# A two-layer transformer megakernel: a new order of the second layer's attention tasks, with its PSUM banks dealt out anew

## What was changed

All five tables of phase C get new times, and so do the tables of the D tasks that run at its end. `BANK` deals the three shared banks out anew: `v` goes from the third to the second, `Y1a` from the third to the first, `PR` from the first to the third. The MLP's output banks, the waits on the phase before, and the wait of `D T` follow from that.

```diff
-                obank = [banks[6], banks[7]] if l1 else [banks[7], banks[5]]
+                obank = [banks[6 if l1 else 7], banks[5]]
...
-                T_PE = {"T": 8.873, "k": 15.427, "q": 23.777, "S0": 31.014, "S1": 33.045, "S2": 34.555, "v": 35.681,
-                        "S3": 38.01, "S4": 40.744, "S5": 42.439, "S6": 44.188, "ST0": 45.464, "S7": 45.969,
-                        "ST1": 46.179, "ST2": 47.881, "AV0": 49.547, "ST3": 49.794, "ST4": 53.848, "ST5": 56.473,
-                        "AV1": 57.182, "ST6": 58.258, "ST7": 59.568, "AV2": 60.441, "AV3": 62.162, "Y1a": 63.046,
-                        "Y1b": 67.583, "Y2": 68.314, "PR": 75.354}
...
+                T_PE = {"T": 0, "k": 3.171, "q": 4.373, "S0": 19.088, "S1": 19.694, "S2": 21.148, "S3": 23.761,
+                        "S4": 26.526, "v": 29.019, "S5": 29.878, "S6": 31.795, "S7": 33.388, "ST0": 33.515,
+                        "ST1": 34.831, "ST2": 35.618, "ST3": 37.006, "AV0": 38.861, "ST4": 38.968, "AV1": 40.04,
+                        "ST5": 40.806, "ST6": 45.369, "AV2": 45.992, "ST7": 46.841, "Y1a": 47.81, "AV3": 49.831,
+                        "Y1b": 51.439, "Y2": 58.994, "PR": 64.436}
...
-                BANK = {"T": 1, "q": 2, "k": 1, "v": 2, "Y1a": 2, "Y1b": 0, "Y2": 0, "PR": 0}
...
+                NEXT_PE = {"D T": 525.5, "D up0": 537, "D up1": 539, "D T1": 543, "D up2": 545.9, "D up3": 546.1,
+                           "D down0": 549.5, "D down1": 550.5, "D down2": 555.1}
...
+                BANK = {"T": 1, "q": 2, "k": 1, "v": 1, "Y1a": 0, "Y1b": 0, "Y2": 0, "PR": 2}
...
-                        if b.reg is None and (name, b.off) == ("v", 0):
+                        if b.reg is None and (name, b.off) == ("q", 1):
                             prev.e_res.wait(eng, Seq(None, NB - 2))
-                        if b.reg is None and (name, b.off) == ("Y1b", 0):
+                        if b.reg is None and (name, b.off) == ("Y1a", 0):
                             prev.e_res.wait(eng, LAST)
 
                     def d_T(b):
-                        e_lok.wait(eng, LAST)
+                        e_vev.wait(eng, LAST)
                         heads["D"].norm.transpose(eng, FIRST, heads["D"].head_bank)
```

More of the change, by code:

```diff
@@ new lines, in phase_l1_attention @@
+                T_ACT = {"hi_h": 0.241, "hi_k": 2.777, "hi_q": 9.243, "vout": 30.915, "exp0": 32.929, "exp1": 34.026,
+                         "exp2": 34.134, "exp3": 37.344, "exp4": 37.846, "Y0": 41.298, "exp5": 41.594, "exp6": 45.637,
+                         "exp7": 47.998, "Y1": 49.607, "hi_y": 59.775}
+                T_DVE = {"stats": 0, "lo_h0": 8.113, "lo_h1": 10.119, "lo_k0": 18.404, "lo_k1": 20.073, "lo_q0": 22.107,
[3 rows of a table added]
+                T_POOL = {"root": 0, "xhat": 6.184, "xb": 63.091, "lo_y": 72.501, "res": 75.638}
@@ new lines, in phase_l1_attention @@
+                T_SP = {"z0": 10.144, "k0": 10.534, "z1": 15.855, "q0": 19.984, "k1": 21.242, "q1": 24.11, "md0": 30.969,
+                        "md1": 38.408, "gates": 55.676}
+                NEXT_PE = {"D T": 525.5, "D up0": 537, "D up1": 539, "D T1": 543, "D up2": 545.9, "D up3": 546.1,
+                           "D down0": 549.5, "D down1": 550.5, "D down2": 555.1}
+                NEXT_ACT = {"D hi": 527.5, "D w2 hi0": 535.1, "D w2 hi1": 536.1, "D w2 hi2": 537.1, "D w2 hi3": 540,
+                            "D gelu0": 544.1, "D gelu1": 544.2, "D hi1": 544.5, "D gelu2": 545.7, "D gelu3": 546.5}
@@ new lines, in phase_l1_attention @@
+                NEXT_DVE = {"D stats": 516, "D xhat": 521, "D lo": 535, "D stats1": 535.01, "D xhat1": 541.8,
+                            "D lo1": 544.6, "D split0": 552.1, "D split1": 553, "D split2": 560.6, "D split3": 560.7}
+                NEXT_POOL = {"D root": 517, "D root1": 535, "D w2 lo0": 543.4, "D w2 lo1": 543.5, "D w2 lo2": 543.8,
+                             "D w2 lo3": 543.9, "D xb": 569}
+                NEXT_SP = {"D w2": 532, "D gates": 553, "D gates1": 554}
+                BANK = {"T": 1, "q": 2, "k": 1, "v": 1, "Y1a": 0, "Y1b": 0, "Y2": 0, "PR": 2}
```

## The computation

```python
shift_msa, scale_msa, gate_msa, shift_mlp, scale_mlp, gate_mlp = split(silu(c) @ w_ada + b_ada, 6)
x_mod = _ln(x) * (1 + scale_msa) + shift_msa
k, q, v = split(x_mod @ w_qkv, 3)                     # 16 heads x 16 channels
w = softmax(einsum('bqhc,bkhc->bhqk', q / 16, k))     # 16 x 256 x 256 for each sequence
y = einsum('bhqk,bkhc->bqhc', w, v)
x = x + gate_msa * (y @ w_proj + b_proj)
h = gelu((_ln(x) * (1 + scale_mlp) + shift_mlp) @ w_mlp1 + b_mlp1)
x = x + gate_mlp * (h @ w_mlp2 + b_mlp2)
```

## Baseline

| | before |
|---|---|
| time, median of 3 runs | 1647.88 us (1646.03 to 1648.76) |
| profiled execution, its own time | 1646.03 us |
| its span in the profile | 1644.2 us |
| PE (TensorE) busy | 1607.7 us (98%) |
| DVE (VectorE) busy | 1272.3 us (77%) |
| ACT (ScalarE) busy | 848.5 us (52%) |
| share of the chain that ended last | PE 92%, DVE 4%, ACT 1%, issue 1% |

### Its profile

One profiled execution on the slowest core, in us unless ns is written; L12 is line 12 of the kernel. 1 busy time (PEld: TensorE's weight loads), 2 busy tenths in 40 slices (PEclk: granted clock), 3 DMA queues, 4 the chain that ended last, 5 costly groups with the idle time before them and its releaser, 6 DMA issues.

```text
span 1644.2 us, 42675 instructions
## 1 busy us (share of the span) xinstructions
PE 1607.7 (98%) x14558; PEld 1444.3 (88%) x14558; DVE 1272.3 (77%) x2891; ACT 848.5 (52%) x1696; POOL 485.5 (30%) x638
## 2 busy tenths in 40 slices
PE   7999999999999999899999999999998999999998
PEld 7999999999999999677777777777767999999998
DVE  5788887676666777888888888888885777777775
ACT  3666664333333344666776677667764333333332
POOL 2333321122121222233433343334324221212211
PEclk9999999999999999999999999999999999999999
DMA  6600001000000001333333333323330111111111
GB/s 182 201 20 19 19 17 54 5 1 1 0 0 0 0 2 44 97 111 101 105 103 114 98 103 104 114 96 106 103 113 33 40 51 40 38 51 38 46 43 39
DMA packets 103422, 100.67 MB, mean 61 GB/s; under 512 B 18657, under 2 KB 93857, under 8 KB 103345
## 3 DMA queue, kind: packets, MB, share of 16 engines
q1 hardware_dynamic: 103184, 99.61, 19.4%
q0 software_dynamic: 160, 0.04, 0.1%
HBM read 38.62 MB, written 8.55 MB: 29 GB/s over the span
## 4 chain that ended last, share of the span: by engine, by line
PE 92%; DVE 4%; ACT 1%; issue 1%; DMA 0%; DVEq 0%; ACTq 0%; SPq 0%; POOL 0%
PE bank L207 64%; PE bank L1534 7%; PE bank L1516 7%; PE bank L1502 5%; PE bank L329 3%; PE bank L1544 2%; DVE B_g_lo L982 1%; PE bank L1552 1%; PE bank L696 1%; DVE C_negmax L1670 1%; PE bank L400 1%; PE bank L189 1%; DMA A_w_film<-in_L_cond_film_w 0%; DVE B_g_hi L980 0%; ACT B_g L971 0%
## 5 line engine op out<-in xcount | busy, mean ns | idle before, releaser
L1670 DVE TENSOR_REDUCE C_negmax<-bank 128x4 f32<-128x1024 f32 x256 | 313.2, 1223 | 51.1 <-PE bank L1502 47.5
L1615 ACT ACTIVATE C_probs<-bank 128x1024 f32<-128x1024 f32 x256 | 262.4, 1025 | 160.5 <-PE bank L1516 160.3
L296 POOL TENSOR_TENSOR m_rstd<-m_var,neghalf 128x2 f32<-128x2 f32 x64 | 52.3, 818 | 585.1 <-DVE m_var L287 300.4
L971 ACT ACTIVATE B_g<-bank,B_bias 128x256 f32<-128x256 f32 x256 | 107.4, 471 | 218.2 <-PE bank L207 212.4
L971 ACT ACTIVATE D_g<-bank,D_bias 128x256 f32<-128x256 f32 x256 | 107.3, 470 | 217.5 <-PE bank L207 217.5
L207 PE MATMUL bank<-B_wt_w_hi,B_g_lo 128*128 128x256 f32 x512 | 146.6, 286 | 4.2 <-DVE B_g_lo L982 3.9
L207 PE MATMUL bank<-D_wt_w_hi,D_g_lo 128*128 128x256 f32 x512 | 146.7, 287 | 2.6 <-DVE D_g_lo L982 1.8
L207 PE MATMUL bank<-m_h_hi,B_wt_w_lo 128*128 128x256 f32 x512 | 147.2, 288 | 0.0
L207 PE MATMUL bank<-m_h_hi,D_wt_w_lo 128*128 128x256 f32 x512 | 146.9, 287 | 0.0
L1516 PEld LDWEIGHTS bank<-C_qs,C_kx 64*128 64x128 f32 x1024 | 78.0, 186 | 76.9 <-ACT C_probs L1615 44.1
L207 PE MATMUL bank<-D_wt_w_lo,D_g_hi 128*128 128x256 f32 x512 | 144.6, 282 | 0.0
(11 more groups left out here) (248 smaller groups left out, 4934.4 us busy)
## 6 DMA issues: line engine op xcount, KB each, us to landing
C_qs<-C_q_hi SPq DMA_DIRECT2D x128, 128.0 KB
C_kx<-C_k_hi SPq DMA_DIRECT2D x128, 128.0 KB, 2.6
C_qs<-C_q_lo SPq DMA_DIRECT2D x64, 128.0 KB
C_kx<-C_k_lo SPq DMA_DIRECT2D x64, 128.0 KB, 2.1
C_gbc<-mod_rows SPq DMA_DIRECT2D x32, 256.0 KB, 3.3
D_gbc<-mod_rows SPq DMA_DIRECT2D x32, 256.0 KB, 3.3
out<-xres SPq DMA_DIRECT2D x32, 256.0 KB, 3.5
xres<-in_x SPq DMA_DIRECT2D x4, 1792.0 KB, 11.2
```

The source lines that it names most:

```text
L296: self.e_rstd.by(eng.tensor_tensor(self.rstd[:, :], self.var[:, :], neghalf[:, :], ALU.pow))
L971: ins = eng.activation(g[u][:, d * S:(d + 1) * S], hbank[u][:, d * S:(d + 1) * S], func, bias=per_seq(bias1, 2 * u + d, b))
L1615: e_exp.by(eng.activation(probs[t % NP][:, :], stpair[:, :], ACT.Exp, scale=scl))
L1670: e_max.by(eng.tensor_reduce(m4[:, :, :, j], spair[:, :].rearrange("p (e q k) -> p e q k", e=2, q=TH), AX, ALU.max, negate=True))
```

## Timing with the edit

The edit cost 0.82% of the run time.

| | before | changed |
|---|---|---|
| time, median of 6 runs each | 1646.44 us | 1660.26 us (1658.61 to 1661.97) |
| ratio to before | | 1.0082 (95% interval 1.0070 to 1.0092) |
| profiled execution, its own time | 1646.03 us | 1662.78 us |
| its span | 1644.2 us | 1660.9 us |

The change made the kernel 13.8 us slower. The span grew by 16.7 us and the busy time of TensorE by 4.2 only (1607.7 to 1611.9 us, with the same 14558 matmuls), so most of what was added is idle time of TensorE.

A forecast was written before the change was run, and what follows sets the result against it. The prediction took the loop as bound by TensorE's own work and short waits hidden in its stream. It summed -2 us for the loops and -2 us for the end of phase C to about 1644 us, range 1630 to 1658.

The forecast's parts named there:

- 2 us from the loops: Phase C's loops: nearly even each, yet -2 us allowed over some 30 sequences.
- a shorter end: End of phase C: D tasks standing earlier fill about half of TensorE's 3.8 us idle, -2 us.
- a new wait in the loop: Phase C loop, ST0, AV3, ST1: only a 1.00 us AV covers a 1.03 us exponential and two hand-overs, about +0.2 us.
- the sum that came out even: Phase C loop: about -0.2 us from switches and about +0.2 us from waiting leave it nearly even.
- One change-over less: Phase C loop on TensorE: four switches from score or value products to full-width work, not five, about -0.2 us.
- The way to the slower side: VectorE tasks between max3 and max4 stretch S4 to S5, 0.3 us for each of 30 sequences, about 1657 us; slower 0.32.

## Afterwards

### Why the prediction was wrong

The prediction was 1644 us, 4 us less than the 1647.88 us then measured before: 2 us from the loops and 2 from a shorter end, with 1658 us as its upper bound. Measured were 1660.26 us beside 1646.44, 13.8 us slower: about 3.6 us at the start of phase C, 6.7 in its loops and 4.8 at its end.

**The main cause is a new wait in the loop, and it was named but put too small.** In the new order only AV3 (a product with the values, 1.00 us) stands between ST0 and ST1, two transposed score products that write the same pair of banks, and ST1 waits for the exponential of ST0 (1.03 us and its hand-overs). From the start of ST0 to the end of ST1 that takes 1.99 us. When the first exponential of each sequence was cut to half, with the rest of its output left unwritten, so that it ended within AV3, it took 1.68 us; 27 loops took 493.5 us in place of 499.9, and 6.1 of the 13.8 us were gone. The prediction put this wait at +0.2 us a loop; the two times differ by 0.31. The 1.19 us from the end of ST0 to the start of ST1 are what it foresaw, 0.19 more than AV3; what it left out is that ST0 and ST1 at either side of the gap took 0.29 and 0.51 us, and without it 0.24 and 0.44.

**The step that failed in the loop is the sum that came out even.** One change-over less from score products to full-width products was to give back 0.2 us, as much as the new wait was to cost. The saving came: the projection PR behind the transposes T takes 1.42 us, before 1.60. The Trainium skill (TensorEngine Tiling (Array Packing), Key Properties) states that changing the tiling mode, and not just the tile, drains TensorE; the 0.18 us of this trace fit that. Freed of its new waits, the new order is indeed faster: with the first exponential halved and the transfer z1 moved behind q0 (and two edits that act elsewhere) a loop took 18.02 us, before it was 18.23. But as it stood it took 18.39 us, so its waits cost 0.37 and not 0.2: halving the exponential alone brought 18.16, moving z1 as well the other 0.14. Against the kernel before, the loop lost 0.16 us, and over 27 loops that is 4.3 of the 6.7 us that the loops lost. The 2 us that the prediction took off for loops that come out nearly even had no term behind them.

**Transfers were left out of the sum.** In the new queue the transfer z1 waits for the last ST of two sequences before and stands ahead of q0, whose transfer S0 needs next. That cost S0 about 0.2 us in every other loop once the exponential was short; with z1 moved alone the steady loops took 18.36 and 18.42 us in turn, as with the change (18.35 and 18.41): S0 stands behind ST1, and ST1's longer wait hid most of it. Early in phase C there also are long waits for the same transfer, 2.0 us recorded in the loops against none before. In the run with z1 moved alone they were 0.2 us, but with all four edits 2.2 us, behind transfers that landed after 4.58 and 4.11 us. So z1's place is not shown to be their cause, and the cause stays open.

**The start of phase C was left out as well.** It takes about 3.6 us more (45.5 us before, 48.0 to 50.5 in four executions with the new start). These are the busy times from 650 to 690 us before, with the change, and with z1 moved behind q0 (PE, PEld, DVE, ACT, POOL, clock, DMA share, GB/s):

```profile
650.00:690.00 40.00, 33.37 (x294) 25.17 (x293) 31.46 (x61) 23.84 (x33) 7.81 (x13) 0.87 0.26 80
650.00:690.00 40.00, 32.90 (x265) 25.22 (x264) 30.23 (x56) 22.00 (x31) 7.12 (x12) 0.79 0.23 73
650.00:690.00 40.00, 32.85 (x279) 25.34 (x277) 31.34 (x62) 23.64 (x34) 6.13 (x10) 0.87 0.23 75
```

With the change TensorE is busy about as long and finishes 265 matmuls in place of 294: it idles in waits of up to 1.7 us (before, up to 1.4), and the clock then stays at 1.2 GHz longer. But the clock is the smaller part. In two of the four executions its mean over this stretch was 0.87, as before, and the start took 48.0 and 48.8 us; in the other two it was 0.79, and the start took 49.4 and 50.5. So 2.5 to 3.2 us are there at the clock of the kernel before, and the lower clock goes with about 1.5 us more. Which wait of the new order makes up the larger part stays open: with all four edits the start was still 3.1 us longer than before. The table load of ScalarE (1.28 us, as the Trainium skill has it for every set in ScalarE: Activation LUTs, What ACT_TABLE_LOAD costs) stood on the path; moved off it, the time could not be told from the change's.

**The end has the wrong sign.** The earlier tasks of the next phase, D, were to fill half of TensorE's idle time, -2 us; the end took 74.8 to 78.7 us in three executions with the new end and new loops, before 72.2. One wait there comes from these very tasks: GpSimd takes its tasks in order, `D root1` stood ahead of a `lo_y` (the low part of PR's input), GpSimd sat idle for 10.25 us until the statistics of `D root1` came, and PR waited 3.0 us for that `lo_y`. With `D root1` behind `lo_y` that wait was gone, and from one PR to the next there passed 20.7 us in place of 24.0 to 25.7, but the gain of the whole kernel, 3 us by the medians, is not clear of the scatter. An earlier place in a queue was read as work that fills gaps; it also was a blocker.

**The way to the slower side was the wrong one.** Three small VectorE tasks between the maxima of S3 and S4 were to stretch S4 to S5, 0.3 us a loop, 1657 us. In the changed kernel's loop S4 takes 0.43 us, like the two other S that stand only an AV and an ST behind the S before, and S5 takes 0.24: nothing waits for those tasks. In the profiles with z1 moved, with `D root1` moved and with the table early, S5 did take 0.57 to 0.61 us in three or four loops of each, since the two instructions of one of those tasks took 0.6 and 0.5 us in place of 0.2, and the maximum of S4 came late. That is some 0.35 us in a few loops and not in each, 1.4 us at most. That 1657 us lies near the measured time is chance.

With all four edits together (exponential halved, z1 behind q0, `D root1` late, table early) the kernel took 1647.72 us beside 1647.11 before, a ratio of 1.0003. That is no undoing place by place, since the loops came out 2.3 us shorter than before and paid for most of a start that stayed 3.1 us longer. The four gained 13.0 us together and 15 us alone by the ratios, and the gain of the exponential is the only one that is clear by itself.

### What to carry to other kernels

Where one buffer goes back and forth between two engines, list for each hand-over what work lies between in the new order, and compare its least time with the other engine's time and the hand-overs; one place that is short by 0.3 us costs that in each loop, whatever the average busy shares are. Where two waits end at nearly the same place, taking one away shows the other: here moving the transfer gained nothing clear alone, and 0.14 us a loop once the exponential was short. Read the start, the loop and the end of a pipelined phase as three sums, and give the start one too. When a task of the next phase is moved up in an in-order queue, look at what it waits for and at what stands behind it.

### What the runs showed of the hardware

Twelve matmuls took 1.42 us at a granted clock of 1.00 and 2.86 us at 0.50, which is 2.4 and 1.2 GHz. At the start of phase C the clock fell after TensorE had waited 1.4 and 1.5 us with short score products between. In the run with z1 moved, whose TensorE order is the changed kernel's, it was back at 0.99 between 660 and 662 us and fell again, while in the changed kernel's profile it stayed at 0.50 until about 675 us; their starts took 48.0 and 49.4 us.

In all seven profiles the casts of 128x16 maxima on VectorE took 0.16 to 0.18 us wherever GpSimd was idle beside them. Those that took longer, up to 0.72 us, all ran beside a GpSimd instruction; most that ran beside one were no longer for it.
